# A recommendation tower: 16-bit ids, late loads held behind the first Gram, and a lookup between the Gram's halves

## The chip, the cores and the metric

One core of a Trainium2 chip. The metric is the device time of one execution in microseconds, as the median of repeated runs.

## The reference, cut to what matters

```
e  = stack([tbl_f[ids[:, f]] for f in range(26)], axis=1)   # 2048 x 26 x 128
sd = einsum('bfd,bd->bf', e, dense)                         # each vector with the dense one
ss = einsum('bfd,bgd->bfg', e, e)                           # all pairs of vectors
z  = concat([dense, sd, ss[:, iu, ju], dense], axis=1)      # iu, ju: upper triangle without the diagonal
h  = relu(z @ W_top1 + b_top1)                              # 512
h  = relu(h @ W_top2 + b_top2)                              # 256
y  = h @ W_top3                                             # 2048 x 1
```

The largest table has 125,000 rows; the nine smallest have 1,000 or 1,250.

## The kernel before

The batch is cut into 16 tiles of 128, worked on in pairs (`pair`, and `q` 0 or 1 within it). Rows of 17 tables are gathered by GpSimd's indirect DMAs and turned by TensorE (`turn`); rows of the nine small tables are looked up for both tiles of a pair at once (`look`): VectorE makes a one-hot from the ids (`mark`), and TensorE multiplies it with the table, which ScalarE and VectorE have split into a high and a low part (`split_table`). ScalarE copies the results into `emb` (the second tile's through `side`), TensorE forms one small product per sample (`products`, the Gram, in two halves), VectorE turns it and packs the pairs (`turn_gram`), and three layers follow a tile later. In the first pair the last two small tables (`EXTRA`) are gathered instead of looked up, so that their copies can be loaded later. One-hots lie in three buffers, so each waits for the lookup three before it; a lookup also waits for its table's split, and the second tile's Gram for `place` and for the lookups ahead of it in TensorE's program. The lookups of a pair are made during the pair before it.

Of the kernel before, what the change touches and what calls it, by code (L numbers as in the profile page):

```python
# [26 lines left out]
F32 = mybir.dt.float32  # L27
F32R = mybir.dt.float32r
I32 = mybir.dt.int32
ALU = mybir.AluOpType  # L30
ACT = mybir.ActivationFunctionType

BATCH = 2048
# [85 lines left out]
def build(nc, dense, ids, picks, tables, w1_pairs, w1_dense, b1, w2, b2, w3, out):  # L119
    with ExitStack() as ctx:  # L120
        def sb(name, shape, dt=F32):
            return ctx.enter_context(nc.sbuf_tensor(name, shape, dt))
# [23 lines left out]
        low = [sb(f"low{k}", [KR, CHS[k], D], F32R) for k in range(NP)]  # L146

        row_i = {ch: sb(f"row_i{ch}", [KR, ch], I32) for ch in sorted(set(CHS))}
        ids_here = [sb(f"ids_here{k}", [P, 2 * P], I32) for k in range(NP)]
        hot = [sb(f"hot{r}", [KR, max(CHS), 2 * P], F32R) for r in range(HOTS)]  # L150

        side = sb("side", [D, NP, P])
# [104 lines left out]
        @block.sync  # L257
        def _(sp):
            def load_dense(pair, q, fresh):
                if not fresh:  # L260

                    sp.wait_ge(transposed, 2 * NG * pair + (NG * q + 1 - 2 * NG))
                sp.dma_start(rows[q][:, 0, :], dense[bass.ds((2 * pair + q) * P, P), :]).then_inc(dense_loaded[q], 16)

            def load_picks(pair, k):
                if not is_pair(pair, 0):

                    sp.wait_ge(hot_ready, NP * pair + (k + 1 - NP))
                here = picks[bass.ds(NP * pair + k, 1), :].broadcast_to([P, 2 * P])
                sp.dma_start(ids_here[k][:, :], here).then_inc(picks_loaded[k], 16)  # L270

            def load_table(k):
                rows_of = tables[PICKED[k]].rearrange("(p c) d -> p c d", c=CHS[k])
                for lo, hi in ((0, EVEN), (EVEN, KR)):
                    sp.dma_start(raw[k][lo:hi, :, :], rows_of[lo:hi]).then_inc(raw_loaded[k], 16)

            sp.dma_start(idx[:, 0, :], ids[:, 0, :]).then_inc(first_ids_loaded, 16)
            for k in range(NP - len(EXTRA)):
                load_picks(0, k)
                load_table(k)  # L280
                if k == 1:
                    load_dense(0, 0, True)
                if k == 3:
                    sp.dma_start(idx[:, 1:TILES, :], ids[:, 1:TILES, :]).then_inc(rest_ids_loaded, 16)
            for k in range(4):
                load_picks(1, k)
            for k in EXTRA:
                load_table(k)
            load_dense(0, 1, True)
            for k in range(4, NP):  # L290
                load_picks(1, k)
            sp.dma_start(w1d, w1_dense).then_inc(w1d_loaded, 16)
            sp.dma_start(w1p[:, :, :], w1_pairs).then_inc(consts_loaded, 16)
            sp.dma_start(b1s[:, :], b1).then_inc(consts_loaded, 16)
            sp.dma_start(w2s[:, :, :], w2).then_inc(consts_loaded, 16)
            sp.dma_start(b2s[:, :], b2).then_inc(consts_loaded, 16)
            sp.dma_start(w3s[:, :], w3).then_inc(consts_loaded, 16)
            for pair in range(1, PAIRS_OF_TILES):
                load_dense(pair, 0, False)
                if pair < PAIRS_OF_TILES - 1:  # L300
                    for k in range(HOTS):
                        load_picks(pair + 1, k)
                load_dense(pair, 1, False)
                if pair < PAIRS_OF_TILES - 1:
                    for k in range(HOTS, NP):
                        load_picks(pair + 1, k)
# [46 lines left out]
        def _(act):  # L353
            def split_table(n):

                k = SPLIT_ORDER[n]
                if n > 0:

                    act.wait_ge(low_ready, n)
                act.wait_ge(raw_loaded[k], 32)  # L360
                nc.scalar.copy(split.bitcast(F32R), raw[k][:, 0:SPLIT_CH, :]).then_inc(high_ready, 1)  # L361
                nc.scalar.copy(high[k][:, :, :], raw[k][:, :, :]).then_inc(high_ready, 1)

            def move_extra(q):

                if q == 0:
                    act.wait_ge(looked_up, NP)
                else:

                    act.wait_ge(extra_turned, 1)  # L370
                bank = psT[FIRST_BANK["extra", 0] if q == 0 else EXTRA_BANK]
                nc.scalar.copy(emb[q][:, :, NR + EXTRA[0]:NR + NP],
                               bank[:, 0:len(EXTRA), :].rearrange("d s b -> d b s")).then_inc(
                                   *((look_moved, len(EXTRA)) if q == 0 else (extra_moved, 1)))
# [5 lines left out]
            def move_look(pair, g, fresh):  # L380

                act.wait_ge(looked_up, NP * pair + (g + 1))
                if not fresh:


                    emb_free(pair, 0)
                    act.wait_ge(placed, pair)
                bank = psT[FIRST_BANK["look", g] if fresh else BANK[1, "look", g]]
                nc.scalar.copy(emb[0][:, :, NR + g], bank[:, 0, :])  # L389
                nc.scalar.copy(side[:, g, :], bank[:, 1, :]).then_inc(look_moved, 1)  # L390
# [17 lines left out]
            def place(pair, fresh):  # L408

                act.wait_ge(look_moved, NP * pair + NP)  # L410
                if not fresh:

                    act.wait_ge(gram_done, 2 * pair)
                n = NP - len(EXTRA) if fresh else NP
                nc.scalar.copy(emb[1][:, :, NR:NR + n],  # L415
                               side[:, 0:n, :].rearrange("d s b -> d b s")).then_inc(placed, 1)

            def fill(pair, q, stage, fresh, looks):
                for kind, g in stage:
                    if kind == "turn":  # L420
                        move_turn(pair, q, g, fresh)
                    elif looks:
                        move_look(pair + 1, g, False)
# [62 lines left out]
            move_look(0, 5, True)  # L486
            move_turn(0, 0, 4, True)
            move_look(0, 6, True)
            split_table(6)
            move_extra(0)  # L490
            place(0, True)
            split_table(7)
            fill(0, 1, STAGES[1][0], True, True)
            split_table(8)
            fill(0, 1, STAGES[1][1], True, True)
            fill(0, 1, STAGES[1][2], True, True)
            move_extra(1)
            take_features(0, 0)
            hidden1(0, 0)
# [26 lines left out]
        def _(dve):  # L526
# [60 lines left out]
            mark(0, 6, True)  # L587
            split_table(5)
            split_table(6)
            mark(1, 0, False)  # L590
            mark(1, 1, False)
            mark(1, 2, False)
            split_table(7)
            mark(1, 3, False)
            split_table(8)
            mark(1, 4, False)
            dve.wait_ge(w1d_loaded, 16)
            nc.vector.tensor_tensor(w1x[:, :], w1d[:, 0, :], w1d[:, 1, :], ALU.add).then_inc(w1x_ready, 1)
            dve.wait_ge(w1x_ready, 1)
            turn_gram(0, 0)  # L600
            for k in range(5, NP):
                mark(1, k, False)
            turn_gram(0, 1)

            def step(pair, looks):
# [15 lines left out]
        def _(pe):  # L621
# [117 lines left out]
                                            start=(k == 0), stop=(k == M2 - 1))  # L739
                last.then_inc(l3_done, 1)  # L740

            def step(pair, q, fresh, looks):


                pass_on(pair, q, STAGES[q][0], looks)
                if not fresh:
                    layer2(pair - 1, q)
                pass_on(pair, q, STAGES[q][1], looks)
                if not fresh:
                    layer3(pair - 1, q)  # L750
                pass_on(pair, q, STAGES[q][2], looks)
                if fresh and q == 1:

                    pe.wait_ge(look_moved, NP + [x for x in PASSAGE if x[1] == "look" and
                                                 BANK[x] == EXTRA_BANK][-1][2] + 1)
                    turn_extra(1)
                    pe.wait_ge(consts_loaded, 16 * N_CONSTS)
                    pe.wait_ge(w1x_ready, 1)
                if not fresh or q == 1:
                    layer1_dense(*before(pair, q))  # L760
                    turn_features(*before(pair, q))
                products(pair, q, 0)
                if not fresh or q == 1:
                    layer1(*before(pair, q))
                products(pair, q, 1)

            pe.wait_ge(ident_ready, 1)
# [10 lines left out]
                    turn(0, 0, g)  # L778
            pe.wait_ge(pads_zeroed, 1)
            products(0, 0, 0)  # L780
            products(0, 0, 1)
            step(0, 1, True, True)
            with pe.Fori(1, PAIRS_OF_TILES - 1) as pair:
                step(pair, 0, False, True)
                step(pair, 1, False, True)

            final = PAIRS_OF_TILES - 1
            step(final, 0, False, False)
            pass_on(final, 1, LAST_STAGES[0], False)
            layer2(final - 1, 1)  # L790
            pass_on(final, 1, LAST_STAGES[1], False)
# [54 lines left out]
```

## Time and profile before

| | |
|---|---|
| median of 3 runs | 389.55 us (386.08 to 389.89) |
| the profiled execution | 386.54 us, span 384.7 us |
| TensorE, matmuls | 348.1 us, 90% of the span |
| VectorE | 233.0 us, 61% |
| ScalarE | 152.6 us, 40% |
| GpSimd | 261.8 us, 68% |
| chain that ended last | TensorE 84%, "issue" 7%, GpSimd 3%, DMA 3%, ScalarE 2% |

The span is what the hardware profiler saw of one execution. Busy shares are averages over the start, in which tables are loaded and split, and the repeated pairs. "Issue" is time in which an engine waited for nothing that the profile shows.

### The profile page before, as it was taken

The numbers are of one execution on the slowest core, as the hardware profiler recorded it, in microseconds if no ns is written. First come the engines' busy times: TensorE is split into PE (matmuls) and PEld (weight loads), VectorE is DVE, ScalarE is ACT, GpSimd is POOL, SyncE is SP. The second block draws the span as 40 slices with busy tenths as digits, with TensorE's granted clock in tenths as the row PEclk, the third lists the DMA queues.
The fourth block names the chain that finished last, engine by engine and source line by source line (L and its number), as shares of the span: only waits on it lengthen the run. The fifth ranks groups of instructions, "written<-read, shape, count | busy, mean of one in ns | idle before, by whom it ended". The sixth has DMA issues, their size and how long they took to land.

```text
span 384.7 us, 14837 instructions
## 1 busy us (share of the span) xinstructions
PE 348.1 (90%) x6476; PEld 326.3 (85%) x6476; DVE 233.0 (61%) x134; ACT 152.6 (40%) x393; POOL 261.8 (68%) x284
## 2 busy tenths in 40 slices
PE   1857496999999999999999999999999999998987
PEld 1756396988999899988999899989999889987876
DVE  5794949628891668618792678709693568803330
ACT  1776352233532544223632444224632444323613
POOL 6777777777777777777777777777777777771000
PEclk9998579899999999999999999999999999999999
DMA  7999933423334244423353243423343222220000
GB/s 181 259 253 271 272 89 71 101 62 90 84 99 81 59 97 93 98 53 90 77 99 82 61 89 95 94 59 86 81 91 88 61 55 55 55 55 17 3 3 2
DMA packets 23799, 35.69 MB, mean 93 GB/s; under 512 B 6707, under 2 KB 17859, under 8 KB 23773
## 3 DMA queue, kind: packets, MB, share of 16 engines
q0 software_dynamic: 8832, 18.11, 19.4%
q1 hardware_dynamic: 14908, 17.21, 18.6%
q8 instruction: 19, 0.31, 0.3%
q14 instruction: 8, 0.06, 0.0%
q10 hardware_dynamic: 32, 0.01, 0.0%
HBM read 35.29 MB, written 0.01 MB: 92 GB/s over the span
## 4 chain that ended last, share of the span: by engine, by line
PE 84%; issue 7%; POOL 3%; DMA 3%; ACT 2%; ACTq 0%
PE psT L636 37%; PE psG L685 13%; PE psM L717 12%; PE psT L655 8%; PE psM L730 7%; POOL rows L328 3%; PE psM L708 3%; DMA rows<-tbl,idx 2%; PE psM L738 2%; PE psM L698 1%; DMA idx<-ids 0%; ACT emb L399 0%; PE psT L717 0%; ACT psM L361 0%; ACT h L439 0%
## 5 line engine op out<-in xcount | busy, mean ns | idle before, releaser
L328 POOL DMA_INDIRECT rows<-tbl,idx x272 | 257.2, 946 | 83.8 <-issue 80.5
L534 DVE TENSOR_TENSOR hot<-ids_here,psR 125x2048 fp32r<-125x2048 int32 (+1 forms) x70 | 169.1, 2451 | 17.0 <-PE psT L636 12.5
L560 DVE STREAM_TRANSPOSE gram<-psG 128x864 f32<-128x864 f32 (+1 forms) x32 | 43.3, 1438 | 113.9 <-PE psG L685 113.8
L636 PE MATMUL psT<-hot,high 125*128 125x256 f32 x596 | 89.6, 295 | 6.3 <-issue 3.5
L636 PEld LDWEIGHTS psT<-hot,high 125*128 125x128 f32 x596 | 78.4, 195 | 9.5 <-issue 5.6
L636 PE MATMUL psT<-hot,low 125*128 125x256 f32 x596 | 84.6, 286 | 0.0
L636 PEld LDWEIGHTS psT<-hot,low 125*128 125x128 f32 x596 | 78.0, 193 | 0.0
L389 ACT COPY emb<-psT 128x128 f32<-128x128 f32 x70 | 28.7, 410 | 109.5 <-PE psT L636 109.5
L685 PE MATMUL psG<-emb 128*27 128x27 f32 x4096 | 53.0, 195 | 14.0 <-issue 8.4
L685 PEld LDWEIGHTS psG<-emb 128*27 128x27 f32 x4096 | 44.4, 105 | 23.4 <-issue 17.6
L399 ACT COPY emb<-psT 128x512 f32<-128x512 f32 (+1 forms) x80 | 43.7, 559 | 18.5 <-PE psT L655 18.5
L655 PE MATMUL psT<-ident,rows 128*128 128x128 f32 x288 | 43.9, 279 | 4.8 <-DMA rows<-tbl,idx 2.4
L717 PE MATMUL psM<-feat,w1p 117*128 117x128 f32 x372 | 45.8, 279 | 0.5
L717 PEld LDWEIGHTS psM<-feat,w1p 117*128 117x128 f32 x372 | 42.9, 192 | 1.6 <-issue 0.7
L439 ACT ACTIVATE h<-psM,b1s 128x128 f32<-128x128 f32 x62 | 17.7, 367 | 62.1 <-PE psM L717 62.1
L655 PEld LDWEIGHTS psT<-ident,rows 128*128 128x128 f32 x288 | 33.2, 142 | 7.7 <-issue 5.2
L730 PE MATMUL psM<-h,w2s 128*128 128x128 f32 x256 | 31.9, 276 | 0.6 <-issue 0.5
L730 PEld LDWEIGHTS psM<-h,w2s 128*128 128x128 f32 x256 | 30.0, 192 | 1.0 <-issue 0.7
L390 ACT COPY side<-psT 128x128 f32<-128x128 f32 x70 | 23.5, 336 | 0.0
L415 ACT COPY emb<-side 128x1152 f32<-128x1152 f32 (+1 forms) x8 | 18.0, 2254 | 0.0
L447 ACT ACTIVATE h<-psM,b2s 128x128 f32<-128x128 f32 x32 | 10.1, 368 | 18.9 <-PE psM L730 18.9
L708 PE MATMUL psM<-xT,w1x 128*128 128x128 f32 x124 | 16.4, 275 | 0.0
(38 smaller groups left out, 123.8 us busy)
## 6 DMA issues: line engine op xcount, KB each, us to landing
ids_here<-picks SPq DMA_DIRECT2D x70, 128.0 KB, 3.2
rows<-tbl,idx POOLq DMA_INDIRECT x272, 2.9
raw<-tbl SPq DMA_DIRECT2D x6, 448.0 KB
raw<-tbl SPq DMA_DIRECT2D x3, 560.0 KB
rows<-dense SPq DMA_DIRECT2D x16, 64.0 KB
w1p<-w_pairs SPq DMA_DIRECT2D x1, 702.0 KB
gram<-w_dense SPq DMA_DIRECT2D x1, 512.0 KB
w2s<-w SPq DMA_DIRECT2D x1, 512.0 KB
```

The source lines that it names most:

```text
L328: pool.indirect_dma_start(out=rows[q][:, s, :], out_offset=None, in_=tables[f], in_offset=bass.IndirectOffsetOnAxis(ap=idx[:, tile, f:f + ...
L389: nc.scalar.copy(emb[0][:, :, NR + g], bank[:, 0, :])
L390: nc.scalar.copy(side[:, g, :], bank[:, 1, :]).then_inc(look_moved, 1)
L399: last = nc.scalar.copy(emb[q][:, :, slots[0]:slots[-1] + 1], bank[:, 0:len(slots), :].rearrange("d s b -> d b s"))
L534: nc.vector.tensor_tensor(hot[k % HOTS][:, 0:ch, :], ids_here[k][0:KR, :].unsqueeze(1).broadcast_to([KR, ch, 2 * P]), psR[0:KR, row_at[ch] ...
L560: nc.vector.transpose(dst, src).then_inc(gram_turned, 1)
L636: last = nc.tensor.matmul(bank[:, 0:2, :], part, one, start=(m == 0), stop=(m == len(parts) - 1))
L655: last = nc.tensor.transpose(bank[:, j, :], rows[q][:, s, :], ident[:, :])
L685: last = nc.tensor.matmul(psG[c * SLOT:c * SLOT + NV, bank, g * NV:(g + 1) * NV], emb[q][:, b, 0:NV], emb[q][:, b, 0:NV], start=True, stop ...
L708: nc.tensor.matmul(where[m], w1x[:, m * P:(m + 1) * P], xT[q][:, :], stop=False, start=(m == 0 or (m == M1 // 2 and where is h1_halves)))
L717: last = nc.tensor.matmul(where[m], w1p[:, k, m * P:(m + 1) * P], feat[:, k, :], start=False, stop=(done is not None and m == ms[-1] and k ...
L730: last = nc.tensor.matmul(psH2[:, m, :], w2s[:, k, m * P:(m + 1) * P], h1[:, k, :], start=(k == 0), stop=(k == M1 - 1))
```

## The change

The looked-up ids are stored and loaded as 16-bit integers. The loads of the two late tables and of the layers' weights are issued only after the first Gram is done; the remaining ids and the second tile's dense rows are issued after the seventh table. TensorE makes the first lookup of the next pair between the two halves of the first Gram. ScalarE moves the gathered extras before the seventh split, and does the splits of the late tables later; VectorE forms the sum of the two dense weights and turns the first Gram after all nine one-hots. The copy from `side` to `emb` runs through its elements column by column.

```
-        ids_here = [sb(f"ids_here{k}", [P, 2 * P], I32) for k in range(NP)]
+        ids_here = [sb(f"ids_here{k}", [P, 2 * P], I16) for k in range(NP)]
 # SyncE
-                if k == 3:
-                    sp.dma_start(idx[:, 1:TILES, :], ids[:, 1:TILES, :]).then_inc(rest_ids_loaded, 16)
-            for k in range(4):
+            sp.dma_start(idx[:, 1:TILES, :], ids[:, 1:TILES, :]).then_inc(rest_ids_loaded, 16)
+            load_dense(0, 1, True)
+            for k in range(NP):
                 load_picks(1, k)
+
+            sp.wait_ge(gram_done, 1)
             for k in EXTRA:
                 load_table(k)
-            load_dense(0, 1, True)
-            for k in range(4, NP):
-                load_picks(1, k)
             sp.dma_start(w1d, w1_dense).then_inc(w1d_loaded, 16)
             sp.dma_start(w1p[:, :, :], w1_pairs).then_inc(consts_loaded, 16)
 # ScalarE
-                nc.scalar.copy(emb[1][:, :, NR:NR + n],
-                               side[:, 0:n, :].rearrange("d s b -> d b s")).then_inc(placed, 1)
+                nc.scalar.copy(emb[1][:, :, NR:NR + n].rearrange("d b s -> d s b"),
+                               side[:, 0:n, :]).then_inc(placed, 1)
...
             move_look(0, 6, True)
+            move_extra(0)
             split_table(6)
-            move_extra(0)
             place(0, True)
+            fill(0, 1, STAGES[1][0], True, True)
+            fill(0, 1, STAGES[1][1], True, True)
             split_table(7)
-            fill(0, 1, STAGES[1][0], True, True)
+            fill(0, 1, STAGES[1][2][0:4], True, True)
             split_table(8)
-            fill(0, 1, STAGES[1][1], True, True)
-            fill(0, 1, STAGES[1][2], True, True)
+            fill(0, 1, STAGES[1][2][4:], True, True)
 # VectorE
             split_table(6)
-            mark(1, 0, False)
-            mark(1, 1, False)
-            mark(1, 2, False)
+            for k in range(6):
+                mark(1, k, False)
             split_table(7)
-            mark(1, 3, False)
             split_table(8)
-            mark(1, 4, False)
+            for k in range(6, NP):
+                mark(1, k, False)
             dve.wait_ge(w1d_loaded, 16)
             nc.vector.tensor_tensor(w1x[:, :], w1d[:, 0, :], w1d[:, 1, :], ALU.add).then_inc(w1x_ready, 1)
             dve.wait_ge(w1x_ready, 1)
             turn_gram(0, 0)
-            for k in range(5, NP):
-                mark(1, k, False)
             turn_gram(0, 1)
 # TensorE (what step(0, 1, ...) did is now written out behind the first Gram)
             products(0, 0, 0)
+            pass_on(0, 1, STAGES[1][0][0:1], True)
             products(0, 0, 1)
-            step(0, 1, True, True)
+            pass_on(0, 1, STAGES[1][0][1:], True)
+            pass_on(0, 1, STAGES[1][1], True)
+            pass_on(0, 1, STAGES[1][2], True)
...
+            turn_extra(1)
+            pe.wait_ge(consts_loaded, 16 * N_CONSTS)
+            pe.wait_ge(w1x_ready, 1)
+            layer1_dense(0, 0)
+            turn_features(0, 0)
+            products(0, 1, 0)
+            layer1(0, 0)
+            products(0, 1, 1)
 # host
-    arrays["picks"] = all_ids[:, PICKED].reshape(PAIRS_OF_TILES, 2 * P, NP).transpose(0, 2, 1).reshape(-1, 2 * P)
+    halves = np.ascontiguousarray(all_ids).view(np.int16).reshape(BATCH, NF, 2)
+    arrays["picks"] = halves[:, PICKED, 0].reshape(PAIRS_OF_TILES, 2 * P, NP).transpose(0, 2, 1).reshape(-1, 2 * P)
```

## Rows read from the trace of the kernel before

**Rows 1.** Windows of the start: busy us (instructions) per engine, TensorE's clock, DMA share, GB/s.
```profile
40.00:50.00 10.00, 4.64 (x157) 4.36 (x152) 7.15 (x5) 2.11 (x3) 7.56 (x9) 0.50 0.86 233
...
100.00:110.00 10.00, 10.00 (x86) 9.55 (x85) 8.69 (x5) 4.04 (x13) 7.56 (x9) 1.00 0.41 93
```

**Rows 2.** VectorE's timeline: start and length in us, line, work, idle time before it.
```profile
51.54 2.29 DVE L534 TENSOR_TENSOR hot<-ids_here,psR 125x2048 fp32r<-125x2048 int32 x1 [4.39 <-PE psT L636]
...
58.88 0.69 DVE L598 TENSOR_TENSOR w1x<-gram 128x512 f32<-128x512 f32 x1
59.61 2.71 DVE L560 STREAM_TRANSPOSE gram<-psG 128x864 f32<-128x864 f32 x2
...
62.79 10.47 DVE L534 TENSOR_TENSOR hot<-ids_here,psR 125x2048 fp32r<-125x2048 int32 x4
```

**Rows 3.** TensorE's timeline of the same stretch.
```profile
46.94 0.78 PE L685 MATMUL psG<-emb 128*27 128x27 f32 x48 [5.36 <-issue]
...
75.98 0.38 PE L645 MATMUL psT<-ident,extra 128*128 128x128 f32 x2
```

More of the change, by code:

```diff
@@ L29 @@
 I32 = mybir.dt.int32
+I16 = mybir.dt.int16
 ALU = mybir.AluOpType
@@ L740, in layer3, with step @@
                 last.then_inc(l3_done, 1)
-            def step(pair, q, fresh, looks):
+            def step(pair, q, looks):
                 pass_on(pair, q, STAGES[q][0], looks)
-                if not fresh:
-                    layer2(pair - 1, q)
+                layer2(pair - 1, q)
                 pass_on(pair, q, STAGES[q][1], looks)
-                if not fresh:
-                    layer3(pair - 1, q)
+                layer3(pair - 1, q)
                 pass_on(pair, q, STAGES[q][2], looks)
[L752 to L761, printed above, removed]
+                layer1_dense(*before(pair, q))
+                turn_features(*before(pair, q))
                 products(pair, q, 0)
-                if not fresh or q == 1:
-                    layer1(*before(pair, q))
+                layer1(*before(pair, q))
                 products(pair, q, 1)
@@ L780, in _ @@
             products(0, 0, 0)
+            pass_on(0, 1, STAGES[1][0][0:1], True)
             products(0, 0, 1)
-            step(0, 1, True, True)
+            pass_on(0, 1, STAGES[1][0][1:], True)
+            pass_on(0, 1, STAGES[1][1], True)
+            pass_on(0, 1, STAGES[1][2], True)
+            pe.wait_ge(look_moved, NP + [x for x in PASSAGE if x[1] == "look" and
+                                         BANK[x] == EXTRA_BANK][-1][2] + 1)
+            turn_extra(1)
[6 more added lines that the diff above has]
+            products(0, 1, 1)
             with pe.Fori(1, PAIRS_OF_TILES - 1) as pair:
-                step(pair, 0, False, True)
-                step(pair, 1, False, True)
+                step(pair, 0, True)
+                step(pair, 1, True)
             final = PAIRS_OF_TILES - 1
-            step(final, 0, False, False)
+            step(final, 0, False)
             pass_on(final, 1, LAST_STAGES[0], False)
```

## The prediction

> The steady part belongs to TensorE, busy 10.00 of 10 us from 100 us on [rows 1]; there the change only halves the id transfers and reorders one ScalarE copy, both off that path. The time is decided before about 77 us, where TensorE is busy only 4.64 of the 10 us from 40 us on [rows 1].
>
> There VectorE sets the end. Its chain of one-hots and splits stands idle 4.39 us for the second round's first lookup [rows 2], because TensorE stalls 5.36 us inside the first Gram [rows 3]. The last four one-hots (10.47 us) come after the weight sum and the Gram's turning [rows 2], and the lookups they feed end at 75.98 us [rows 3].
>
> Moving the extra copy ahead of a split starts the Gram about 2 us sooner; a lookup between its halves frees a one-hot buffer and fills the stall, worth up to the 4.4 us of idleness. Moving weight sum and turning (0.69 + 2.71 = 3.4 us) behind the one-hots brings nothing: the features then wait for them. About 1.5 us more I add, as an estimate, for the earlier Gram and smaller transfers; 1 us I take off, since the late tables are now issued only when the Gram is done, near 46 us, and their splits stand in VectorE's chain. That makes 5 us net. GpSimd's rows should stay ahead. From about 387.5 us, within the spread of the runs, that is 382.5 us.
>
> The strongest way to no gain or a loss is that the first Gram's end slips to about 52 us behind its lookup, so that both late tables hold up VectorE by 5 us more and the remaining ids hold up the gathers; then the time is about 391 us.
>
> I predict 382.5 us, with a range of 376.5 to 388 us; faster by over 1% 0.66, within 1% 0.29, slower by over 1% 0.05.

## The result and the profile after

Both kernels were run 20 times for this comparison.

| | median, us | range, us | ratio to before, 95% interval |
|---|---|---|---|
| before | 388.75 | 385.56 to 392.06 | |
| changed | 383.92 | 382.84 to 388.18 | 0.9907 (0.988 to 0.9934) |

The change makes the kernel 0.93% faster; by the ratio that is 3.6 us of 388.75, by the two medians 4.8 us.

The windows of the changed kernel's start, in the columns of [rows 1]:

```profile
40.00:50.00 10.00, 9.39 (x176) 9.08 (x177) 8.12 (x5) 2.29 (x7) 7.56 (x9) 0.68 0.41 108
60.00:70.00 10.00, 6.69 (x43) 6.72 (x44) 9.97 (x6) 0.60 (x3) 7.56 (x9) 0.66 0.61 165
100.00:110.00 10.00, 10.00 (x85) 9.56 (x83) 8.99 (x4) 4.12 (x13) 7.56 (x9) 1.00 0.34 72
```

From 40 to 50 us TensorE is now busy 9.39 us instead of 4.64 [rows 1]. From 60 to 70 us it is still idle a third of the time.

VectorE's timeline of the changed kernel, which answers to [rows 2]:

```profile
37.09 1.22 DVE L550 TENSOR_TENSOR low<-raw,psM 125x1024 fp32r<-125x1024 f32 x1 [5.51 <-ACT high L362]
38.23 8.88 DVE L535 TENSOR_TENSOR hot<-ids_here,psR 125x2048 fp32r<-125x2048 int16 x4
48.98 4.65 DVE L535 TENSOR_TENSOR hot<-ids_here,psR 125x2048 fp32r<-125x2048 int16 x2 [1.88 <-PE psT L634]
54.44 0.42 DVE L548 TENSOR_TENSOR low<-raw,high 125x256 fp32r<-125x256 f32 x1 [0.81 <-ACT high L362]
...
58.92 0.42 DVE L548 TENSOR_TENSOR low<-raw,high 125x256 fp32r<-125x256 f32 x1 [2.93 <-ACT high L362]
...
60.40 8.28 DVE L535 TENSOR_TENSOR hot<-ids_here,psR 125x2560 fp32r<-125x2560 int16 x3
68.59 0.69 DVE L598 TENSOR_TENSOR w1x<-gram 128x512 f32<-128x512 f32 x1
69.31 2.73 DVE L561 STREAM_TRANSPOSE gram<-psG 128x864 f32<-128x864 f32 x2
72.07 0.52 DVE L569 COPY packed<-gram 128x351 f32<-128x351 f32 x1
```

The one-hots are done near 68.7 us; the sum of the weights and the Gram's turning follow and end near 72.6 us. TensorE's timeline of the changed kernel, which answers to [rows 3]:

```profile
35.44 1.77 PE L683 MATMUL psG<-emb 128*27 128x27 f32 x128 [0.86 <-ACT emb L372]
40.61 2.05 PE L634 MATMUL psT<-hot,high 125*128 125x256 f32 x8 [3.40 <-DVE hot L535]
42.46 1.91 PE L634 MATMUL psT<-hot,low 125*128 125x256 f32 x8
44.30 2.08 PE L683 MATMUL psG<-emb 128*27 128x27 f32 x128
...
63.31 2.48 PE L634 MATMUL psT<-hot,high 125*128 125x256 f32 x10 [5.21 <-issue]
65.59 1.90 PE L634 MATMUL psT<-hot,low 125*128 125x256 f32 x10
...
72.12 0.38 PE L643 MATMUL psT<-ident,extra 128*128 128x128 f32 x2
72.34 1.06 PE L706 MATMUL psM<-xT,w1x 128*128 128x128 f32 x8
73.24 0.49 PE L696 MATMUL psM<-ident,packed 128*117 128x128 f32 x3
```

The 5.36 us stall inside the Gram [rows 3] is gone, and the lookups of the second round end at 72.12 instead of 75.98 us, 3.9 us sooner. The 5.21 us named "issue" is a wait for a one-hot in all but name: VectorE's timeline has the first of its last three one-hots from 60.40 us, a third of 8.28 us, so until about 63.2 us, and the lookup starts at 63.31 us.

One pair of traces would mislead here. The profiled spans, 384.7 and 384.2 us, differ by 0.5 us only: the profiled execution of before (386.54 us) lies near the fast end of its range, and that of the change (386.00 us) above the median of its own. The 3 us won at the start are seen in where the repeated pairs begin. TensorE's first such row, before and then changed:

```profile
84.52 1.09 PE L655 MATMUL psT<-ident,rows 128*128 128x128 f32 x8 [0.17 <-issue]
```

```profile
81.49 1.09 PE L653 MATMUL psT<-ident,rows 128*128 128x128 f32 x8 [0.17 <-issue]
```

What follows that row lasted 300.2 us before and 302.7 us changed. That the change slowed the repeated pairs is not shown by this: in copy_behind, a kernel below whose repeated pairs are those of the changed kernel, it lasted 300.2 us too (382.7 less 82.54 us).

### The profile page after: what moved, and what is told of

It is laid out like the page before. It is cut to its first block, busy times and chain, and to the rows that moved or that the text cites. A ratio compares the mean times of both kernels' runs of the same rounds, so it can differ in the third digit from the quotient of the medians.

```text
span 384.2 us, 14837 instructions
## 1 busy us (share of the span) xinstructions
PE 348.0 (91%) x6476; PEld 324.9 (85%) x6476; DVE 232.8 (61%) x134; ACT 153.2 (40%) x393; POOL 261.6 (68%) x284
## 4 chain that ended last, share of the span: by engine, by line
PE 84%; issue 6%; DVE 4%; ACT 3%; DMA 1%; SPq 0%; ACTq 0%; DVEq 0%
PE psT L634 37%; PE psG L683 13%; PE psM L715 12%; PE psT L653 8%; PE psM L728 7%; PE psM L706 3%; DVE hot L535 3%; PE psM L736 2%; DMA raw<-tbl 1%; DVE low L550 1%; PE psM L696 1%; ACT psM L361 1%; ACT high L362 1%; ACT emb L399 1%; PE psT L715 0%
## 5 line engine op out<-in xcount | busy, mean ns | idle before, releaser
L535 DVE TENSOR_TENSOR hot<-ids_here,psR 125x2048 fp32r<-125x2048 int16 (+1 forms) x70 | 169.2, 2451 | 14.2 <-PE psT L634 9.7
L634 PE MATMUL psT<-hot,high 125*128 125x256 f32 x596 | 88.6, 293 | 12.7 <-issue 5.2
L634 PEld LDWEIGHTS psT<-hot,high 125*128 125x128 f32 x596 | 77.4, 193 | 16.1 <-issue 11.4
L683 PE MATMUL psG<-emb 128*27 128x27 f32 x4096 | 54.8, 194 | 8.5 <-issue 4.2
L653 PE MATMUL psT<-ident,rows 128*128 128x128 f32 x288 | 43.1, 276 | 3.3 <-issue 2.1
L439 ACT ACTIVATE h<-psM,b1s 128x128 f32<-128x128 f32 x62 | 17.7, 367 | 63.2 <-PE psM L715 63.2
L415 ACT COPY emb<-side 128x1152 f32<-128x1152 f32 (+1 forms) x8 | 19.3, 2408 | 0.0
```

The lines of the kernel that those rows point to most:

```text
L535: nc.vector.tensor_tensor(hot[k % HOTS][:, 0:ch, :], ids_here[k][0:KR, :].unsqueeze(1).broadcast_to([KR, ch, 2 * P]), psR[0:KR, row_at[ch] ...
L634: last = nc.tensor.matmul(bank[:, 0:2, :], part, one, start=(m == 0), stop=(m == len(parts) - 1))
L653: last = nc.tensor.transpose(bank[:, j, :], rows[q][:, s, :], ident[:, :])
L683: last = nc.tensor.matmul(psG[c * SLOT:c * SLOT + NV, bank, g * NV:(g + 1) * NV], emb[q][:, b, 0:NV], emb[q][:, b, 0:NV], start=True, stop ...
```

## The experiments

The first question was which part brings the gain: the loads that are held back (theory A) or the new order on the engines (rival B). All ratios are to the kernel before on the same chip (medians 389.03 us for the first four kernels, 388.07 us for the last two). Each kernel was run 10 times, look_behind 4 times.

### no_hold: the change without the held loads

```
-            sp.wait_ge(gram_done, 1)
             for k in EXTRA:
                 load_table(k)
```

> The changed kernel with one wait fewer: the two late tables and the weights are issued at once, not after the first Gram. Theory A (the gain is the held loads: without them the DMA queues stay full past 40 us, as before, and TensorE stalls over 4 us in the early program with no data awaited): about 388 us, and a stall of several us without a releaser comes back between 35 and 50 us. Rival B (the gain is the new order of copies, lookups and one-hots): within 1 us of the changed kernel, about 384 us, since the order is kept.

Measured: 385.84 us (385.04 to 387.11), ratio 0.9934 (0.9907 to 0.9961). Two thirds of the gain stand without the hold. The stall did not come back; TensorE waits 3.11 us for the first one-hot at about the same place:

```profile
42.24 2.05 PE L633 MATMUL psT<-hot,high 125*128 125x256 f32 x8 [3.11 <-DVE hot L534]
```

The lookups end at 73.6 us instead of 72.12. The interval overlaps that of the full change, so whether the hold itself is worth anything here (0.3% by the two ratios) stays unsettled.

### hold_only: the kernel before with the held loads alone

```
-            for k in EXTRA:
-                load_table(k)
             load_dense(0, 1, True)
             for k in range(4, NP):
                 load_picks(1, k)
+            sp.wait_ge(gram_done, 1)
+            for k in EXTRA:
+                load_table(k)
             sp.dma_start(w1d, w1_dense).then_inc(w1d_loaded, 16)
```

> The kernel before, with only the two late tables and the weights issued after the first Gram; every order on the compute engines as before. Theory A: the 5.36 us stall inside the first Gram is gone and the time is 384 to 386 us, so most of the gain is had by this alone. Rival B: within 1 us of the kernel before, about 388.5 us; if table split 7, which stands early in the order before, now waits for its late table, 1 to 3 us more.

Measured: 389.84 us (387.25 to 392.52), ratio 1.0022 (0.9983 to 1.006): nothing gained. From TensorE's and ScalarE's timelines:

```profile
45.26 0.63 PE L686 MATMUL psG<-emb 128*27 128x27 f32 x48 [1.17 <-issue]
```

```profile
52.22 1.02 ACT L362 CAST psM<-raw 125x1024 fp32r<-125x1024 f32 x1 [9.79 <-DMA raw<-tbl]
```

The stall inside the Gram does shrink, from 5.36 to 1.17 us, as theory A has it, and still nothing is won: the early split of the late table now waits 9.79 us for its load. This run alone cannot say what the shorter stall would be worth without that wait. With two thirds of the gain standing without the hold, and nothing won by the hold alone, theory A falls as the main cause.

### look_behind and copy_behind: two of the moves undone

The first lookup goes back behind both halves of the Gram:

```
             products(0, 0, 0)
-            pass_on(0, 1, STAGES[1][0][0:1], True)
             products(0, 0, 1)
-            pass_on(0, 1, STAGES[1][0][1:], True)
+            pass_on(0, 1, STAGES[1][0], True)
```

> The changed kernel with the first lookup back behind both halves of the first Gram. My prediction had it that the lookup between the halves fills a stall and frees a one-hot buffer sooner: then 386 us or more. The trace after says otherwise: TensorE stands idle 3.40 us for that lookup's one-hot with the second half (about 2 us) held behind it, so with the lookup behind both halves the second half fills this wait, the late loads start about 7 us sooner, the lookups that follow run about 2 us sooner, and the time is 382 to 384 us.

Measured: 384.79 us (384.05 to 385.1), between the two expectations; the ratio, 0.9894 (0.9833 to 0.9956), is that of the full change within the intervals, so the lookup's place is not the gain. No gain beyond the full change is shown either. The second half stalled again, by 1.35 us. VectorE no longer waits for a lookup, but the last table's split held it again, now 3.69 us:

```profile
38.87 13.27 DVE L535 TENSOR_TENSOR hot<-ids_here,psR 125x2048 fp32r<-125x2048 int16 x6
...
57.97 0.43 DVE L548 TENSOR_TENSOR low<-raw,high 125x256 fp32r<-125x256 f32 x1 [3.69 <-ACT high L362]
```

The gathered extras' copy goes back behind the seventh split:

```
-            move_extra(0)
             split_table(6)
+            move_extra(0)
             place(0, True)
```

> The changed kernel with the gathered extras' copy back behind the seventh split on ScalarE. My prediction counted about 2 us for the earlier Gram: then 385.5 to 386 us. By the trace after, TensorE waits 3.40 us for a one-hot behind the first half anyway, and that one-hot hangs on the seventh split, which this edit moves 0.3 us forward: then the Gram starts 2 us later and nothing is lost, 383.5 to 384.5 us.

Measured: 385.1 us (382.23 to 387.17), ratio 0.9894 (0.9854 to 0.9935). The median lies between the two expectations; the ratio is that of the full change within the intervals. The Gram starts at 38.22 us instead of 35.44, after a wait of 2.75 us for the copy instead of 0.86:

```profile
32.62 1.43 PE L634 MATMUL psT<-hot,high 125*128 125x256 f32 x10 [1.65 <-DVE low L550]
...
38.22 1.79 PE L683 MATMUL psG<-emb 128*27 128x27 f32 x128 [2.75 <-ACT emb L372]
```

The second round's lookups end at 73.00 us, 0.9 us later than in the changed kernel; but the last lookup ahead of the Gram, which the edit does not reach, already starts 0.9 us later in this trace (32.62 against 31.73 us). So the edit itself lost nothing there, as expected from the trace after.

With A fallen and two of the moves worth nothing, what the fast kernels shared was VectorE's order. So the last two runs moved only its sum of the dense weights and the turning of the first Gram (theory C), against my prediction's own sum (rival D).

### turn_late: the kernel before with that move alone

```
-            dve.wait_ge(w1d_loaded, 16)
-            nc.vector.tensor_tensor(w1x[:, :], w1d[:, 0, :], w1d[:, 1, :], ALU.add).then_inc(w1x_ready, 1)
-            dve.wait_ge(w1x_ready, 1)
-            turn_gram(0, 0)
             for k in range(5, NP):
                 mark(1, k, False)
+            dve.wait_ge(w1d_loaded, 16)
+            nc.vector.tensor_tensor(w1x[:, :], w1d[:, 0, :], w1d[:, 1, :], ALU.add).then_inc(w1x_ready, 1)
+            dve.wait_ge(w1x_ready, 1)
+            turn_gram(0, 0)
             turn_gram(0, 1)
```

> The kernel before, with only VectorE's sum of the dense weights and its turning and packing of the first Gram moved behind the last four one-hots of the second round; loads, ids, copies, splits and TensorE's order as before. Theory C (the main gain is this move: 0.69 + 2.71 + 0.52 = 3.9 us leave the way of the one-hots and run beside the lookups that still follow, which end 2.8 us after the last one-hot, and the weights' product of 0.9 us): lookups end near 72.5 us instead of 76, ratio 0.990 to 0.993, about 385.5 us. Rival D, as I predicted (the features wait for the turning, so that the move brings nothing; the gain is the removed idleness of VectorE ahead of it): within 1 us of the kernel before, about 389 us.

Measured: 384.7 us (382.19 to 387.65), ratio 0.9913 (0.9864 to 0.9961): the whole gain by one move. VectorE's timeline, then TensorE's:

```profile
51.43 2.29 DVE L534 TENSOR_TENSOR hot<-ids_here,psR 125x2048 fp32r<-125x2048 int32 x1 [4.38 <-PE psT L636]
...
56.16 12.67 DVE L534 TENSOR_TENSOR hot<-ids_here,psR 125x2048 fp32r<-125x2048 int32 x5
68.75 0.68 DVE L600 TENSOR_TENSOR w1x<-gram 128x512 f32<-128x512 f32 x1
69.47 2.72 DVE L560 STREAM_TRANSPOSE gram<-psG 128x864 f32<-128x864 f32 x2
72.22 0.52 DVE L568 COPY packed<-gram 128x351 f32<-128x351 f32 x1
```

```profile
46.84 0.78 PE L685 MATMUL psG<-emb 128*27 128x27 f32 x48 [5.31 <-issue]
...
68.93 1.43 PE L636 MATMUL psT<-hot,high 125*128 125x256 f32 x10
70.20 1.36 PE L636 MATMUL psT<-hot,low 125*128 125x256 f32 x10
71.40 0.38 PE L645 MATMUL psT<-ident,extra 128*128 128x128 f32 x2
71.62 1.06 PE L708 MATMUL psM<-xT,w1x 128*128 128x128 f32 x8
72.80 0.59 PE L698 MATMUL psM<-ident,packed 128*117 128x128 f32 x3
```

The stall in the Gram (5.31 us) and VectorE's idleness (4.38 us) are as before the change, and yet the lookups end at 71.4 us, 4.6 us sooner than before; the work moved makes up 3.9 us of that. The packed pairs are ready at 72.22 + 0.52 = 72.74 us and used at 72.80 us: TensorE waits 0.3 us for them, and no more.

### turn_early: the changed kernel with that move undone

```
+            dve.wait_ge(w1d_loaded, 16)
+            nc.vector.tensor_tensor(w1x[:, :], w1d[:, 0, :], w1d[:, 1, :], ALU.add).then_inc(w1x_ready, 1)
+            dve.wait_ge(w1x_ready, 1)
+            turn_gram(0, 0)
             for k in range(6, NP):
                 mark(1, k, False)
-            dve.wait_ge(w1d_loaded, 16)
-            nc.vector.tensor_tensor(w1x[:, :], w1d[:, 0, :], w1d[:, 1, :], ALU.add).then_inc(w1x_ready, 1)
-            dve.wait_ge(w1x_ready, 1)
-            turn_gram(0, 0)
             turn_gram(0, 1)
```

> The changed kernel, with VectorE's sum of the dense weights and its turning and packing of the first Gram put back ahead of the last three one-hots; everything else as changed. Theory C: these one-hots and the lookups come 3.9 us later, the features' products with them, 387 to 388.5 us. Rival D: within 1 us of the changed kernel, about 384.5 us.

Measured: 389.07 us (387.36 to 390.86), ratio 1.0034 (1.0 to 1.0069): the whole gain is gone with it. From its VectorE and TensorE timelines:

```profile
64.06 0.52 DVE L569 COPY packed<-gram 128x351 f32<-128x351 f32 x1
64.49 8.28 DVE L535 TENSOR_TENSOR hot<-ids_here,psR 125x2560 fp32r<-125x2560 int16 x3
```

```profile
67.41 2.47 PE L634 MATMUL psT<-hot,high 125*128 125x256 f32 x10 [9.11 <-issue]
...
76.10 0.38 PE L643 MATMUL psT<-ident,extra 128*128 128x128 f32 x2
```

The packed pairs lie ready from 64.6 us and are not used until 77.2 us, while TensorE's wait ahead of these lookups grows from 5.21 to 9.11 us, by the 3.9 us of the move. Here too, the wait named "issue" ends with the first of the three one-hots (64.49 us and a third of 8.28 us, near 67.3 us). The lookups end at 76.10 us, where they ended before the change (75.98 us).

## Why the time came out in the range, and for another reason than predicted

**The main cause.** The gain comes from one move on VectorE: the sum of the dense weights and the turning and packing of the first Gram (0.69 + 2.73 + 0.52 = 3.9 us) stand behind the one-hots instead of ahead of the last ones. With this move alone the kernel before took 384.7 us instead of 388.07 (ratio 0.9913, 0.9864 to 0.9961), as good as the whole change (0.9907); with everything else of the change and this move undone it took 389.07 us (1.0034, 1.0 to 1.0069). The other parts together gave nothing.

**The size.** I forecast 5 us, from 387.5 to 382.5 us, with "faster by over 1%" as the likeliest class. Measured were 383.92 us, inside my range of 376.5 to 388 us, and 0.93%, just short of that class. That the size came out nearly right is luck: the parts that I added up to 5 us earned nothing together, and the part that I put at nothing earned the gain.

**The step that failed.** I wrote that moving the weight sum and the turning behind the one-hots "brings nothing: the features then wait for them", and priced the two at 3.4 us, without the packing (0.52 us). I compared two orders of VectorE's work and left out what TensorE still has to do after the last one-hot: the last table's lookup (with the move alone 68.93 to 71.40 us, 2.5 us), the turn of the extras (0.2 us) and the product with the dense weights (0.9 us), 3.6 us in all. The 3.9 us of VectorE run beside these. With the move alone, the packed pairs were ready at 72.74 us and first used at 72.80 us, after TensorE had waited 0.3 us for them; in the changed kernel they were ready at 72.59 us and TensorE came to them at 73.24 us. In the kernel before they were ready at 62.9 us and first used at 77.1 us, 14 us of slack, bought with one-hots that TensorE waited for:

```profile
62.35 0.52 DVE L568 COPY packed<-gram 128x351 f32<-128x351 f32 x1
```

```profile
77.09 0.49 PE L698 MATMUL psM<-ident,packed 128*117 128x128 f32 x3
```

**The term that was credited and not earned.** I counted up to 4.4 us for VectorE's idleness behind the stall in the first Gram, to be won by a lookup between the Gram's halves. The stall did go (TensorE now waits 3.40 us for a one-hot between the halves), and VectorE's idleness only moved. VectorE's idle times between the sixth split and the last three one-hots sum to 5.37 + 4.39 + 1.39 = 11.15 us before and 5.51 + 1.88 + 0.81 + 2.93 = 11.13 us after. Those of before, beside the 4.39 us already seen:

```profile
37.87 1.22 DVE L549 TENSOR_TENSOR low<-raw,psM 125x1024 fp32r<-125x1024 f32 x1 [5.37 <-ACT high L362]
...
55.21 0.42 DVE L547 TENSOR_TENSOR low<-raw,high 125x256 fp32r<-125x256 f32 x1 [1.39 <-ACT high L362]
```

VectorE waits 2.51 us less for lookups (1.88 instead of 4.39) and 2.35 us more for ScalarE's halves of the two late splits (0.81 + 2.93 instead of 1.39). ScalarE now does the last table's split behind the copy of the second tile's fifth and last turn (56.68 us), so VectorE's half waits until 58.92 us, and the last three one-hots stand behind that half. They start at 60.40 us; with the move alone and all else as before, three equal one-hots (8.28 us of a run of five that ends at 68.8 us) start near 60.5 us. The lookup's place was not what shortened the wait for lookups: with the lookup put back behind both halves, that wait was gone altogether, and the last split held VectorE 3.69 us.

**The earlier Gram.** I forecast that copying the gathered extras ahead of a split starts the Gram about 2 us sooner. TensorE's wait for that copy did fall from 2.75 to 0.86 us, and the Gram started at 35.44 instead of 38.38 us. It was worth nothing that the times show: the lookup placed behind its first half waits for a one-hot until 40.6 us anyway. With the extras' copy put back, the Gram started at 38.22 us and the kernel took 385.1 us (0.9894, 0.9854 to 0.9935), not to be told from the full change. With the lookup put back behind both halves it took 384.79 us (0.9894, 0.9833 to 0.9956).

**The held loads.** I took off 1 us because the late tables' loads now wait for the first Gram. The Gram ended near 46.4 us, about where I put it, and not at the 52 us that I feared. The hold does quieten the DMA queues (share 0.19 from 40 to 47 us, 0.98 before), and the tables did not come late: ScalarE's split of the last one follows its earlier copy with no wait for a load. What these splits cost VectorE came from their place in ScalarE's order and not from the hold: without the hold VectorE waited the same 0.81 and 2.93 us for them, and the changed kernel took 385.84 us (0.9934, 0.9907 to 0.9961), so the hold is worth 0.3% or nothing. Put alone into the kernel before it gave 389.84 us (1.0022, 0.9983 to 1.006), for there an early split waited 9.79 us for its table.

**What held.** The repeated pairs stayed TensorE's: it is busy 10.00 of the 10 us from 100 to 110 us, and 39.1 of the 40 us from 200 to 240 us, before and after. GpSimd's rows stayed ahead: TensorE's waits for gathered rows sum to 2.4 us before and 1.2 us after. The 16-bit ids halve the bytes of their loads, and the one-hot takes as long (median 2288 ns before, 2287 ns after); its other operand and its result stayed 32 bits wide. The Trainium skill, "VectorE: DVE Perf Modes", section "What auto-detection actually checks", gives an operation with two sources, such as this one, the two-per-cycle mode only if every tensor is 16-bit; the trace agrees, for the time did not move.

## What to carry to other kernels

When two engines feed each other in turn, ask of each piece of work on the first how long its result lies unused: packed pairs that lay 14 us marked the piece to move back. Before calling such a move a mere exchange, add up what the second engine still has to do after the last item it waits for; work of up to that length can hide there. Adding up an engine's idle times up to the piece that ends the chain, and not one idle spell, shows whether a wait was removed or only moved.

## What the runs showed that was not expected

A stall of TensorE for which the profile names no releaser was longer where the DMA queues were full. It stands at one place in the program, after 208 of the first Gram's 256 products, whenever the Gram runs in one piece: 5.36 us before and 5.31 us with the VectorE move alone, where the DMA share from 40 to 47 us is 0.98 and 0.99; 1.17 us with the loads held in the kernel before, at a share of 0.20, and 1.35 us in the changed kernel with the lookup put back behind both halves, at 0.21 from 36 to 41 us. In the changed kernel without the hold the share from 40 to 47 us was 1.04 and neither half of the Gram stalled; there TensorE waited 3.11 us for a one-hot between the Gram's halves. In each of the stretches with the stall an instruction queue moves one or two packets of about 0.02 MB. The Trainium skill, "Runtime: NRT & Kernel Launch", section "Instruction fetch mechanics", says that engines fetch their program in 16 KiB blocks over DMA queues of their own and that the cost of going from one block to the next is mostly hidden. The packets' size agrees with the trace; if the fetch is what TensorE waited for, its cost was not hidden here. That it was is inferred and not shown: no run isolated it.

The copy from `side`, turned so that it reads in order and writes with a stride, became slower, from 2312 to 2487 ns at the median for 1,152 elements per partition. It matters little here: it makes up one piece of 0.61 us, near the end, of the chain that ended last, in the kernel before and in the changed one alike.

TensorE's wait also cost clock: after the 5.21 us in the changed kernel, the 20 products of the next lookup take 2.48 + 1.90 us, and those of the one after it 1.36 + 1.36 us; the granted clock from 60 to 70 us is 0.66, between the two levels of 1.2 and 2.4 GHz. With the VectorE move alone, where TensorE hardly waits there, it is 1.00, the upper level, and a lookup of 20 products takes 1.43 + 1.35 us.
